# Layer 2's experts routed to two of eight, and the tridiagonal reduction by panels of eight reflections, hosted by three stages

### What is the reference?

```
def _L2_ffn_ref(x, Wg, bg, W1, b1, W2, b2):
    gate_logits = xf @ Wg + bg
    top_w, top_i = jax.lax.top_k(gate_logits, 2)
    top_w = jax.nn.softmax(top_w, axis=-1)
    w_dense = jnp.sum(jax.nn.one_hot(top_i, E) * top_w[..., None], axis=1)
    for e in range(E):
        h = jax.nn.gelu(xf @ W1[e] + b1[e], approximate=False)
        out = out + w_dense[:, e:e + 1] * (h @ W2[e] + b2[e])

def _L3_gnn_ref(features, A, W1, b1, W2, b2):
    deg = jnp.sum(A, axis=0) + jnp.sum(A, axis=1) - jnp.diagonal(A)
    d_inv_sqrt = jnp.where(deg > 0, jax.lax.rsqrt(deg), 0.0)
    L_norm = d_inv_sqrt[:, None] * (jnp.diag(deg) - A) * d_inv_sqrt[None, :]
    _, U = jnp.linalg.eigh(L_norm)
    ...
```

### What does the change do?

Layer 2's feed-forward now goes through `routed`, as layer 3's did, with weights packed per expert; the dense `moe` and its resident weights are gone. `Reduction` is written anew: eight reflections form a panel, kept as columns of S (v and w pairs); the matrix is updated once per panel by TensorE, and within a panel each new column is corrected by the pairs so far. A reflection is cut in two halves (part 0 and part 1), and a panel ends with two more pieces (parts 2 and 3). Each call of `tensor` or `vector` issues the next piece. The feed-forward of layer 0 hosts 80 reflections, 12 places a step; that of layer 1 hosts 56, 8 places a step; layer 2's `run_experts` hosts the other 118, 4 places a group. Some PSUM banks are moved so that one is free for it.

```diff
     with ExitStack() as st:
         s = sems(core, st, "l1fs", names)
+        house = core.reduction
+        house.host(st, "hh_l1f", 56, 7)
...
-                for n in range(STEPS):
+                for n in range(3):
                     slices_norm_pool(core, pool, s, n)
+                for i in range(STEPS):
+                    if i + 3 < STEPS:
+                        slices_norm_pool(core, pool, s, i + 3)
+                    for h in range(4):
+                        house.gpsimd(pool)
 
...
                     heads(i)
+                    house.tensor(pe)
                     if n < STEPS:
                         token_sums_tensor(core, pe, s, a, n, 0)
                     scores(i)
+                    house.tensor(pe)
                     if n < STEPS:
                         token_sums_tensor(core, pe, s, a, n, 1)
                         turned_weights_tensor(core, pe, s, a, n, 0)
                         slice_tokens_tensor(core, pe, s, a, n)
+                    house.tensor(pe)
...
+        house = core.reduction
+        house.host(st, "hh_l0f", 80, 7)
...
 def layer_2(core, w):
-    with ExitStack() as st:
-        experts = Experts(core, st, "l2f", 8, 0, w["L2_ffn_Wg"], w["L2_ffn_bg"],
-                          [((0, 8), [w["L2_ffn_W1"][e, :, :] for e in range(8)], w["L2_ffn_b1_col"],
-                            [w["L2_ffn_W2"][e, :, :] for e in range(8)], w["L2_ffn_b2"])])
-        stage_l2_gnn(core, w)
-        moe(core, "l2f", experts, 0, core.reduction)
+    stage_l2_gnn(core, w)
+    routed(core, "l2f", w["L2_ffn_Wg"], w["L2_ffn_bg"], w["L2_ffn_pack"], None, None, core.reduction)
...
+    if red:
+        red.host(st, "hh_" + tag, N - 2, 1)
...
             def up(g):
                 pe.wait_ge(s["xT"], g + 1)
                 pe.wait_ge(got_w[g % RING], 16 * (g // RING + 1))
                 for k in range(FK):
+                    if red and k == FK // 2:
+                        red.tensor(pe)
                     if g >= 2 and k % 2 == 0:
                         pe.wait_ge(s["gelu"], FK * (g - 2) + k + 2)
...
                 for a in range(GT):
+                    if red and a:
+                        red.tensor(pe)
...
                     turn(g + 2)
+                if red:
+                    red.tensor(pe)
                 down(g)
+                if red:
+                    red.tensor(pe)
...
                 slots(g)
+                if red:
+                    red.vector(dve)
                 if g + 2 < GROUPS:
                     turned(g + 2)
+                if red:
+                    red.vector(dve)
+                    red.vector(dve)
                 result(g)
+                if red:
+                    red.vector(dve)
 
...
 class Reduction:
...
+    PANEL = 8
+    ALL = N - 2
...
+    def host(self, st, tag, count, bank):
+
+        self.s = sems(self.core, st, tag, self.NAMES)
+        self.first, self.bank = self.done, bank
+        self.done = min(self.done + count, self.ALL)
+        self.turn = {"tensor": 0, "vector": 0, "gpsimd": 0}
+        self.marks = 0
+        clear_block(self.core, self.s)
+
+    def piece(self, engine):
+
+        q = self.turn[engine]
+        self.turn[engine] += 1
+        panel, r = divmod(q, 2 * self.PANEL + 2)
+        k0 = self.first + panel * self.PANEL
+        size = min(self.PANEL, self.ALL - k0)
+        tiles = [0, 1] if k0 < PT else [1]
+        if k0 >= self.done:
+            return None, None, None, None, None
+        if r < 2 * size:
+            return panel, k0 + r // 2, r // 2, r % 2, tiles
+        if r < 2 * size + 2:
+            return panel, k0 + size, size, 2 + r - 2 * size, tiles
+        return None, None, None, None, None
+
+    def tensor(self, pe):
+
+        panel, k, j, part, tiles = self.piece("tensor")
+        if panel is None:
+            return
+        nc, PS, s, S, bank = self.core.nc, self.core.PS, self.s, self.S, self.bank
+        n, J = k - self.first, 2 * j
+        unit = (k + 1) // PT if k < self.ALL else 0
+        spread = lambda ap: ap.to_broadcast([PT, PT])
+        if part == 0:
+            if n:
+                pe.wait_ge(s["hh_x"], n)
+            if panel:
+                pe.wait_ge(s["hh_a"], panel)
+            for t in tiles:
+                for i in tiles:
+                    nc.tensor.matmul(PS[:, bank, t:t + 1], self.A[:, i, t * PT:(t + 1) * PT], S[:, i, 0:1],
+                                     start=(i == tiles[0]), stop=(i == tiles[-1]))
+            for t in tiles:
+                nc.tensor.matmul(PS[:, bank, 2:3 + J], spread(S[:, t, 0:1]), S[:, t, 0:1 + J],
+                                 start=(t == tiles[0]), stop=(t == tiles[-1]))
+            nc.tensor.matmul(PS[:, bank, 32:33 + J], spread(self.upto[:, unit, k:k + 1]), S[:, unit, 0:1 + J],
+                             start=True, stop=True).then_inc(s["hh_t1"], 1)
+        elif part == 1:
+            pe.wait_ge(s["hh_y"], n + 1)
+            for t in tiles:
+                nc.tensor.matmul(PS[:, bank, 64:65], spread(S[:, t, 2 + J:3 + J]), self.y[:, t:t + 1],
+                                 start=(t == tiles[0]), stop=(t == tiles[-1]))
+            nc.tensor.matmul(PS[:, bank, 65:66], spread(self.upto[:, unit, k:k + 1]), self.y[:, unit:unit + 1],
+                             start=True, stop=True).then_inc(s["hh_t2"], 1)
+        elif part == 2:
+            pe.wait_ge(s["hh_signed"], panel + 1)
+            for t in tiles:
+                nc.tensor.transpose(PS[0:J, bank, t * PT:(t + 1) * PT], S[:, t, 1:1 + J], self.core.ident[:, :])
+                last = nc.tensor.transpose(PS[0:J, bank, N + t * PT:N + (t + 1) * PT], self.minus[:, t, 0:J],
+                                           self.core.ident[:, :])
+            last.then_inc(s["hh_turned"], 1)
+        else:
+            c0 = tiles[0] * PT
+            pe.wait_ge(s["hh_rows"], panel + 1)
+            for t in tiles:
+                last = nc.tensor.matmul(PS[:, bank, t * N + c0:(t + 1) * N], self.rows[0:J, 0, t * PT:(t + 1) * PT],
+                                        self.rows[0:J, 1, c0:N], start=True, stop=True)
+            last.then_inc(s["hh_product"], 1)
+
+    def gpsimd(self, pool):
+
+        panel, k, j, part, tiles = self.piece("gpsimd")
+        self.turn["gpsimd"] += 1
+        if panel is None or part > 1:
+            return
+        pool.wait_ge(self.s["hh_s0"], k - self.first + 1)
         self.core.nc.gpsimd.tensor_tensor(self.sc[:, 2:3], self.sc[:, 0:1], self.half[:, :], ALU.pow)\
...
+            .then_inc(self.s["hh_root"], 1)
+    def vector(self, dve):
+
+        panel, k, j, part, tiles = self.piece("vector")
+        if panel is None:
+            return
+        PS, s, S, sc, bank, v = self.core.PS, self.s, self.S, self.sc, self.bank, self.core.nc.vector
...
+        if part == 0:
+            dve.wait_ge(s["hh_t1"], n + 1)
+            v.tensor_scalar(one(0), PS[:, bank, 2:3], 1e-30, None, ALU.max).then_inc(s["hh_s0"], 1)
+            c_sign = mark(v.tensor_scalar(one(3), alpha, 0.0, 0.5, ALU.is_ge, ALU.subtract))
+            if J:
+                mark(v.tensor_copy(swapped(self.rowc), pairs(row)))
+            dve.wait_ge(s["hh_root"], n + 1)
+            behind(mark(v.reciprocal(one(4), one(2))))
+            behind(mark(v.scalar_tensor_tensor(out=one(5), in0=one(0), scalar=one(4), in1=one(2), op0=ALU.mult,
+                                               op1=ALU.add)))
+            behind(mark(v.tensor_scalar(one(6), one(5), one(3), None, ALU.mult)))
+            if J:
+                c_coef = mark(v.scalar_tensor_tensor(out=swapped(self.coef), in0=swapped(self.rowc), scalar=one(6),
+                                                     in1=pairs(dots), op0=ALU.mult, op1=ALU.add))
+            mark(v.scalar_tensor_tensor(out=one(7), in0=alpha, scalar=one(6), in1=one(0), op0=ALU.mult, op1=ALU.add))
+            mark(v.tensor_tensor(one(9), alpha, one(6), ALU.add))
+            mark(v.scalar_tensor_tensor(out=S[:, ts, 2 + J], in0=self.upto[:, ts, k], scalar=one(6), in1=S[:, ts, 0],
+                                        op0=ALU.mult, op1=ALU.add))
+            g = v.scalar_tensor_tensor(out=(self.g if J else self.y)[:, ts], in0=self.A[:, ts, k + 1], scalar=one(6),
+                                       in1=PS[:, bank, ts], op0=ALU.mult, op1=ALU.add)
+            if J:
+                mark(g)
+                behind(c_coef)
+                for t in tiles:
+                    c_z = mark(v.scalar_tensor_tensor(out=self.junk[:, t, 0:J], in0=S[:, t, 1:1 + J], scalar=1.0,
+                                                      in1=self.coef[:, 0:J], op0=ALU.mult, op1=ALU.mult,
+                                                      accum_out=self.z[:, t:t + 1]))
+                behind(c_z)
+                v.tensor_tensor(self.y[:, ts], self.g[:, ts], self.z[:, ts], ALU.subtract).then_inc(s["hh_y"], 1)
+            else:
+                g.then_inc(s["hh_y"], 1)
+        elif part == 1:
```

(146 more changed lines are left out.)

447 lines of the change are left out of this document (76 added, 371 removed).

### What did one profiled run look like?

The page is one execution under the profiler, slowest core; times in us unless marked ns, Lnnn a source line. Parts: engine busy times, 40 slices in busy tenths (PEclk is TensorE's granted clock), DMA queues, the critical chain, the costliest instruction groups (busy, mean ns, idle before and its releaser), DMA issues. The chain is left out here.

```text
span 5826.1 us, 86145 instructions
## 1 busy us (share of the span) xinstructions
PE 4259.3 (73%) x25938; PEld 3244.5 (56%) x25938; DVE 3912.2 (67%) x18572; ACT 1856.0 (32%) x4781; POOL 720.5 (12%) x955
## 2 busy tenths in 40 slices
PE   6958888875997899888888888888860010675775
PEld 5746666653665788766666675656540010454564
DVE  6946666633786445487878788878879999344223
ACT  4634444322664455422222223323320000121232
POOL 1001111010000000011111110001010000146332
PEclk9979999988998999899989999999985555898998
DMA  1010000000000000000000000000000000001456
GB/s 35 1 33 1 1 1 1 1 2 9 1 1 25 22 1 1 1 1 1 1 1 1 1 1 1 1 1 1 1 1 0 0 1 0 1 28 45 152 166 190
DMA packets 84826, 107.57 MB, mean 18 GB/s; under 512 B 13064, under 2 KB 64912, under 8 KB 84368
## 3 DMA queue, kind: packets, MB, share of 16 engines
q1 hardware_dynamic: 75152, 82.89, 4.8%
q0 software_dynamic: 9216, 19.19, 0.9%
HBM read 78.68 MB, written 23.37 MB: 18 GB/s over the span
## 5 line engine op out<-in xcount | busy, mean ns | idle before, releaser
L2074 PE MATMUL PS<-xnT,l2f_w 128*128 128x512 f32 x1024 | 553.0, 666 | 0.0
L2079 PE MATMUL PS<-l2f_w,l2f_hT 128*128 128x128 f32 x4096 | 541.8, 289 | 7.0 <-DVE l2f_acc L2230 7.0
L2148 ACT ACTIVATE l2f_hT<-PS,l2f_b 128x512 f32<-128x512 f32 x512 | 351.3, 686 | 576.3 <-PE PS L2074 555.3
L2079 PEld LDWEIGHTS PS<-l2f_w,l2f_hT 128*128 128x128 f32 x4096 | 502.6, 201 | 7.5 <-issue 7.5
L3029 POOL TENSOR_TENSOR hh_scalars<-hh_scalars,hh_half 128x1 f32<-128x1 f32 x256 | 169.5, 662 | 1473.3 <-DVE hh_scalars L3040 1473.3
L1782 PE MATMUL PS<-l2g_hT,l2g_wih 128*128 128x128 f32 (+3 forms) x1152 | 304.6, 416 | 11.7 <-DVE l2g_hT L1918 11.7
L2074 PEld LDWEIGHTS PS<-xnT,l2f_w 128*128 128x128 f32 x1024 | 190.1, 207 | 138.2 <-issue 138.2
L1782 PEld LDWEIGHTS PS<-l2g_hT,l2g_wih 128*128 128x128 f32 x1152 | 220.0, 198 | 62.4 <-DVE l2g_hT L1918 19.8
L1838 ACT ACTIVATE l2g_gates<-PS,l2g_bias 128x128 f32<-128x128 f32 (+3 forms) x576 | 202.1, 424 | 157.6 <-PE PS L1788 120.3
L3003 PEld LDWEIGHTS PS<-ident,hh_v 128*128 128x128 f32 x768 | 114.0, 201 | 215.3 <-DVE hh_v L3056 202.9
L3003 PE MATMUL PS<-ident,hh_v 128*128 128x128 f32 x768 | 150.8, 308 | 98.0 <-DVE hh_v L3056 97.1
(11 more groups left out here) (689 smaller groups left out, 10790.0 us busy)
## 6 DMA issues: line engine op xcount, KB each, us to landing
l3f_pk<-L_ffn_pack_dram SPq DMA_DIRECT2D x71, 580.0 KB, 3.9
l3f_xs<-routed_rows SPq DMA_DIRECT2D x71, 132.0 KB, 2.2
l3f_yb<-routed_y SPq DMA_DIRECT2D x32, 256.0 KB, 4.4
l2f_w<-L_ffn_W_dram SPq DMA_DIRECT2D x16, 256.0 KB
out_dram<-x_resident SPq DMA_DIRECT2D x16, 256.0 KB, 4.4
l0f_inw<-L_ffn_hy_in_w_T_dram SPq DMA_DIRECT2D x1, 2336.0 KB, 8.4
routed_y<-l3f_y,l3f_slot POOLq DMA_INDIRECT x142, 3.5
routed_rows<-l3f_rows,l3f_at POOLq DMA_INDIRECT x128, 2.3
```

The costliest lines, as they stand in the source:

```text
L2074: nc.tensor.matmul(PS[:, 2 + k, :], w1[:, e, k * PT:(k + 1) * PT], core.xnT[:, :], start=True, stop=True).then_inc(s["h_psum"], 1)
L2079: last = nc.tensor.matmul(PS[:, e_bank(e), t * PT:(t + 1) * PT], hT[:, e % 2, k, t * PT:(t + 1) * PT], w2[:, e, k, :], start=(k == 0), sto ...
L2148: nc.scalar.activation(hT[:, e % 2, k, :], PS[:, 2 + k, :], ACT.Gelu, bias=b1[:, e, k:k + 1]).then_inc(s["gelu_done"], 1)
```

### How fast was the old version?

| | us |
|---|---|
| time, median of 3 (lowest to highest) | 5825.65 (5824.1 to 5833.41) |
| the profiled execution's own time | 5827.95 |
| its span, first to last instruction | 5826.1 |
| TensorE busy (matmuls) | 4259.3 (73%) |
| VectorE busy | 3912.2 (67%) |
| ScalarE busy | 1856.0 (32%) |
| GpSimd busy | 720.5 (12%) |

### Did it help?

Change in run time: +7.5%.

The kernel takes 6263.58 us (6261.2 to 6274.31), against 5827.64 us of the kernel before on the same chip: ratio 1.0751, 95% interval 1.0732 to 1.0769. It is 436 us slower. The profiled execution has a span of 6259.4 us and a mean granted clock of 0.739, where before it was 0.882.

The account below looks back on a forecast made before the run. It took VectorE and TensorE together to bound layer 2's dense experts, and the feed-forwards to be nearer TensorE's limit. 725 us less in layer 2 and 636 more in layers 0 and 1 gave about 5735 us, between 5530 and 5930.

Parts of the forecast that it names:

- Layer 2 was to fall by 725 us: Layer 2's feed-forward, routed: from 1885 to about 1160 us, with sending about 175, gathering about 53, table and starts some 30.
- 7.6 us for a reflection with its share of routed work: Layer 2's routed experts: each of 118 reflections takes about what one takes now, 900 us in all.
- the overlap: Layer 2's routed experts: the 900 us of reflections hide the 5.1 us that a group needs alone.
- Layer 0's steps: Layer 0's feed-forward, hosting 5 reflections in each of 16 steps: 48.0 to 69 us a step, 336 more in all.
- coupled twelve times a step; I take 69: Layer 0's feed-forward: VectorE 33 to 60 us, TensorE 42 to 57, and with their coupling a step of 69.
- Layer 1's steps: Layer 1's feed-forward, hosting 3.5 reflections a step: VectorE 20 to 40 us, step 44, 300 more in all.
- The strongest way to the other side: Feed-forwards: both queues stop at each place, steps 78 and 49 us, 860 more, kernel about 5960; slower overall given 0.33.

### Why was the prediction wrong?

It forecast 5735 us, faster; the kernel takes 6263.58, outside the range and slower. The main cause: a reflection costs its hosts nearly twice what it did. Beside the dense experts it added 3.4 us (the kernel before with its reflections taken out of the experts: steps of 62.3 for 117.2 us); in the three new hosts it adds 6.6 us (the change with all reflections run alone instead: stages shorter by 533, 274 and 861 us). Hosting costs 1668 us for about 880, some 790 more. Routing by itself gives 330: layer 2's feed-forward takes 666 us routed and unhosted, about 1000 dense and unhosted. 790 less 330 is 460, for 436 measured; the other 24 are not accounted for.

The reflection was rewritten too, and the old one was run neither alone nor in the new hosts, so the runs do not separate its new form from its new hosts. VectorE's own work did not grow: an old reflection kept it busy 5.1 us (1541 us in the experts with 256 reflections, 234 without), a new one 3.8 (963 us for 254 alone). And of the 1668 us only 690 are the new instructions: so much is left when the hosted pieces wait for no other engine. The other 980 are the waits between the engines and the lower clock that goes with them.

Layer 2 was to fall by 725 us and fell by 363 (1892 to 1529). The term that failed is 7.6 us for a reflection with its share of routed work, taken from the 7.33 us at which reflections followed one another before. It measured 10.4 (1231 us for 118). The 7.33 was the step's period and not the reflection's price: dense work accounts for 3.9 us of it, at a granted clock of 0.94. The step that failed with it is the overlap, that the 900 us for the reflections hide the 5.1 us that a group needs alone. (Over the intervals between them, 255 and 70, the 7.33 is 7.4 and the 5.1 is 5.2; nothing hangs on it.) Routed, a group takes 5.2 us without reflections, and nothing is hidden: 118 reflections cost the groups 861 us, 7.3 each, and alone they take 6.8 us each, some 800.

Why nothing is hidden there, two mechanisms were shown. First the clock: the stage runs at a granted 0.50, 1.2 GHz, throughout; the same up products have a median of 634 ns in layer 2 and 379 in layer 3, where the granted clock is 0.99. Idle matmuls ahead of the pieces brought the clock to 0.99 and took 246 us from the kernel. Before that stage TensorE had been busy 57 of 220 us, while rows were scattered; in the stage it stopped for VectorE at the pieces (362 us of waits for a reflection's columns, its y and the panel ends), and the clock never rose. Which of the two keeps it down is open: with the host's copies one piece later TensorE stopped for only 208 us and was busy 743 of 955, still at 0.53. The Trainium skill, TensorE: Matmul & The Clock Gate, Part 1 (What's actually happening), says that the throttled state is the default and activity releases it; the trace agrees, 0.50 without the idle matmuls and 0.99 with them. Second the order of the queue: VectorE waited 435 us for TensorE's half of the host work, only to copy rows and results, with half a reflection queued behind the copy. Copies one piece later took 214 us from the kernel with the clock still at 0.53. Idle matmuls and later copies together took 260 and not 460, since the filler then stood on the chain and the square root behind the scatters; the two shares can't be added.

Layer 0's steps were to go from 48 to 69 us and went to 81.7, 533 us in all for 336. VectorE's share was over-estimated, not under: its busy time is 64% of the stretch, about 52 us a step for the 60 predicted. TensorE's was under-estimated, 67 for 57, in part by the clock. The step that failed is "coupled twelve times a step; I take 69". With the same pieces and no waits between the engines a step takes 67.4, so 69 is the price of the instructions, and under 2 us are left in it for the coupling. It costs 14 us a step; the clock, 0.96 before, is 0.79 with the waits and 0.88 without.

Layer 1's steps were to reach 44 us and reached 42.3, 274 us for 300: right in size, but in part by luck. VectorE was to be busy 40 us of a step and is busy 31 (496 of 676 us); without the waits between the engines the step takes 36.7, so 5.6 of it are waits.

The strongest way to the other side that the prediction named, both queues stopping at each place, was the right mechanism. It was priced for the feed-forwards alone (860 us more in them, instructions and waits; 807 measured, of which 320 go with the waits) and left out of layer 2, where it costs most: 660 of the 980 us that go when the pieces wait for no other engine.

### What carries over to other kernels?

The period of a chain beside its host is not the chain's price: run the chain alone, and the host alone, before moving either. Taking work out of a host takes away what the chain hid behind, so a saving on a busy engine has to be judged by what is left to fill the chain's waits. Where a chain is cut into pieces in several in-order queues, a host operation that waits for another engine is better put behind the next piece than ahead of it: here that was worth 214 of 6264 us, until the next queue, GpSimd's, showed the same fault.

### What did the runs show of the hardware?

With all reflections alone the granted clock reads 1.00 from start to end, with TensorE busy 363 of 910 us in the second half. Yet a weight load of the first half of a reflection, 128x128 and always queued behind other products, takes 333 ns there (durations as smallest, median, largest):

```profile
L2812 PEld LDWEIGHTS PS<-hh_s,hh_upto x264: 333/333/333, 1150.4 to 2054.4; 128*128 128x128 f32 x132
```

That is what it takes in layer 2's experts after the change, at a granted 0.50:

```profile
L2812 PEld LDWEIGHTS PS<-hh_s,hh_upto x234: 333/333/333, 3501.6 to 4688.4; 128*128 128x128 f32 x117
```

With the idle matmuls, at 0.99, the same load takes 191:

```profile
L2821 PEld LDWEIGHTS PS<-hh_s,hh_upto x232: 190/191/192, 3510.0 to 4436.6; 128*128 128x128 f32 x116
```

So in this case the weight load's duration tells the level of the clock where the record doesn't. The Trainium skill, TensorE: Matmul & The Clock Gate, Seeing it yourself, warns that such clock events have been unreliable on this chip; the first of the three rows agrees. The price of a reflection alone, 6.8 and 9.3 us, is thus one at the low clock, 1.2 GHz.

The duration of a matmul is no such sign. The product of the matrix with the column has a median of 352 ns alone, 353 in layer 2 after the change and 250 with the idle matmuls, which seems to say the same. But with the host's copies one piece later, at a granted 0.53, it has 250 too, while its weight load has 333. There TensorE reaches it without a pause; alone and after the change TensorE had mostly stopped for the column. This is its row with the copies one piece later:

```profile
L2807 PE MATMUL PS<-hh_s,hh_a x222: 169/250/352, 3518.1 to 4434.5; 128*128 128x1 f32 x111
```
